# A graph-attention kernel: the last 16 tiles summed by row, the running sums scaled inside the loop, sixteen small products ahead of the spread

**Trace summary.** The page is one execution under the profiler, slowest core; times in us unless marked ns, Lnnn a source line. Parts: engine busy times, 40 slices in busy tenths (PEclk is TensorE's granted clock), DMA queues, the critical chain, the costliest instruction groups (busy, mean ns, idle before and its releaser), DMA issues.

```text
span 67.4 us, 950 instructions; the slowest of 8 cores (65.8 to 67.4 us)
## 1 busy us (share of the span) xinstructions
PE 55.7 (83%) x246; PEld 21.7 (32%) x246; DVE 52.7 (78%) x125; ACT 44.5 (66%) x116; POOL 32.6 (48%) x39
## 2 busy tenths in 40 slices
PE   2947990999995999999999799999999999993000
PEld 1324210266322243334343253322234135561000
DVE  2046459782299996998999994999999999979850
ACT  3400606190985997999995979648959999915220
POOL 5006990000000007999996990089999990212200
PEclk9999999757999999999999999999999999999955
DMA  0889999999999999999962000000000000000001
GB/s 0 166 162 181 225 161 146 129 156 153 168 144 182 153 170 146 182 168 173 156 109 58 20 0 0 0 0 0 0 5 10 0 0 0 0 0 0 27 12 44
DMA packets 2470, 5.74 MB, mean 85 GB/s; under 512 B 352, under 2 KB 1120, under 8 KB 2464
## 3 DMA queue, kind: packets, MB, share of 16 engines
q0 software_dynamic: 1152, 4.19, 40.8%
q1 hardware_dynamic: 1168, 1.34, 9.0%
q10 hardware_dynamic: 144, 0.13, 0.7%
HBM read 9.73 MB, written 0.13 MB: 146 GB/s over the span
## 4 chain that ended last, share of the span: by engine, by line
PE 36%; DVE 22%; issue 13%; DMA 10%; POOL 7%; ACT 5%; SPq 2%; DVEq 1%; POOLq 0%; ACTq 0%
PE numer L805 16%; DMA ent<-ent_rows 10%; POOL m_wall L314 7%; PE numer L826 6%; DVE m_wall L402 5%; DVE z L493 5%; ACT prob L654 3%; PE absent L760 3%; PE top L727 2%; PE numer L699 2%; DVE ent_wa L345 2%; DVE s L351 2%; DVE m_row L370 1%; SPq L284 1%; PE numer L703 1%
## 5 line engine op out<-in xcount | busy, mean ns | idle before, releaser
L314 POOL TENSOR_TENSOR m_wall<-m_row,wall 128x512 bf16<-128x512 bf16 x20 | 25.1, 1290 | 19.8 <-DVE m_row L378 15.6
L805 PE MATMUL numer<-prob,ent 128*65 128x512 f32 x52 | 24.9, 600 | 0.5 <-ACT prob L654 0.5
L654 ACT ACTIVATE prob<-z,s_bias 128x512 f32<-128x512 f32 x26 | 18.0, 718 | 3.7 <-DVE z L493 3.7
L493 DVE SCALAR_TENSOR_TENSOR z<-s1p,s_kink,m_wall 128x512 f32<-128x512 f32 x26 | 18.5, 740 | 1.1 <-POOL m_wall L314 1.0
L582 ACT ACTIVATE thermo<-steps_row,s_next 128x128 bf16<-128x128 bf16 x30 | 9.9, 390 | 2.0 <-DVE s_next L439 2.0
L805 PEld LDWEIGHTS numer<-prob,ent 128*65 128x65 f32 x52 | 6.2, 137 | 11.0 <-ACT prob L654 6.4
L760 PE MATMUL absent<-wall,thermo 128*128 128x512 bf16 x32 | 8.2, 384 | 0.0
L709 PE MATMUL turned<-ent,ones 128*128 128x512 f32 x8 | 5.8, 856 | 1.4 <-DMA ent<-ent_rows 1.4
L359 DVE TENSOR_SCALAR wall<-adj 128x2048 bf16<-128x2048 bf16 x8 | 5.8, 729 | 1.3 <-DMA adj<-adj_t 1.3
L345 DVE TENSOR_TENSOR ent_wa<-ent,aux 128x256 f32<-128x256 f32 (+3 forms) x5 | 2.9, 579 | 4.5 <-DMA ent<-ent_rows 2.4
L304 POOL DMA_DIRECT2D adj<-adj_t x8 | 4.4, 595 | 4.0 <-DMA ent<-ent_rows 4.0
(11 more groups left out here) (112 smaller groups left out, 60.2 us busy)
## 6 DMA issues: line engine op xcount, KB each, us to landing
adj<-adj_t POOLq DMA_DIRECT2D x8, 512.0 KB, 17.0
ent<-ent_rows SPq DMA_DIRECT2D x1, 325.0 KB, 6.7
ent<-ent_rows SPq DMA_DIRECT2D x1, 260.0 KB, 4.5
ent<-ent_rows SPq DMA_DIRECT2D x1, 195.0 KB, 6.7
ent<-ent_rows ACTq DMA_DIRECT2D x1, 130.0 KB, 2.1
ent<-ent_rows SPq DMA_DIRECT2D x1, 130.0 KB, 4.0
xt<-x_t SPq DMA_DIRECT2D x1, 128.0 KB, 6.6
xr<-x_rows SPq DMA_DIRECT2D x1, 128.0 KB, 2.0
```

Of the source, the lines that this page charges most:

```text
L314: nc.gpsimd.tensor_tensor(m_wall[:, t % YR, :], m_row[:, g % 2, :], tile_of(wall, t), ALU.add).then_inc(m_wall_by_pool, 1)
L493: nc.vector.scalar_tensor_tensor(out=z[:, t % ZR, :], in0=s1p[:, :], scalar=s2_kink[:, t:t + 1], in1=m_wall[:, t % YR, :], op0=ALU.max, op ...
L654: nc.scalar.activation(prob[:, t, :], z[:, t % ZR, :], ACT.Exp, bias=s2_bias[:, t:t + 1]).then_inc(prob_made, 1)
L805: mm = nc.tensor.matmul(numer[g % 2][0:FE, :], ent[:, t, :], prob[:, t, :], start=t == START[g], stop=t == START[g + 1] - 1, skip_group_ch ...
```

**Timings so far.**

| what | before |
|---|---|
| median of 3 runs | 70.23 us (69.17 to 70.9) |
| the profiled execution: its time | 69.17 us |
| the profiled execution: span of its slowest core (core 1) | 67.4 us |
| spans of all cores | 65.8 to 67.4 us |
| mean granted TensorE clock, by core | 0.948 (core 1) to 0.991 (core 3) |
| PE, DVE, ACT, POOL busy | 83%, 78%, 66%, 48% of the span |

**Computes.**

```python
def gat(item_embs, entity_embs, adj, W, a):       # 4096 x 64, 4096 x 64, 4096 x 4096
    Wh = item_embs @ W
    We = entity_embs @ W
    scores = (Wh @ a[:64, 0])[:, None] + (We @ a[64:, 0])[None, :]
    e = jnp.where(scores > 0, scores, 0.2 * scores)
    e = jnp.where(adj > 0, e, -9e15)
    attention = jax.nn.softmax(e, axis=1)
    return jax.nn.elu(attention @ entity_embs + item_embs)

out = layernorm(x + gat(x, entity_embs, adj, W, a))   # over the 64 features
```

**Patch.** Three things change together. For the tiles of the last group (16 to 31) `prob` becomes the weights, in four blocks of 128 items, and `ent` moves: the sums come out by row, as 128 x 4 x 65, so the last copies to SBUF and the last transposes are gone. The scaling of the sums of the first groups ahead of the last addition moves from VectorE, after all tiles, to ScalarE, after tile 26, and the earlier steps of it (transposes, addition, the earlier scaling, the factor) move ahead by some tiles. Sixteen products of 64 columns are put before TensorE's wait for `end`.

```diff
-RESCALE_AFTER = (-2, 3, 8, 31)
+RESCALE_AFTER = (-2, 3, 8, 24)
-TURN_AT = (7, 16, 23)
-TAKE_AT = (10, 18, 27)
+TURN_AT = (7, 16, 20)
+TAKE_AT = (10, 18, 23)
-SCALE_AFTER = (19, 23, 11)
+SCALE_AFTER = (19, 19, 26)
-TURN_END_AT = (2, 2)
-EXP_FIRST = True
+ROWS_FROM = sum(GROUPS[:-1])
+FILL_EARLY = 16
...
+        def columns(c):
+            return slice(c * FE, (c + 1) * FE)
+        def end_sums_of(n):
+            return numer[(G - 1 + n) % 2][:, 0:CH * FE].rearrange("p (c f) -> p c f", f=FE)
...
-            pool.wait_ge(last_scaled, 1)
+            pool.wait_ge(scaled_made, (G - 2) * CH)
...
-            dve.wait_ge(acc_made, G - 1)
-            dve.wait_ge(rescale_made, G - 1)
-            nc.vector.tensor_tensor(scaled[:, :, :], acc[:, :, :], rescale[:, G - 1, :].unsqueeze(2).to_broadcast([P, CH, FE]),
-                                    ALU.mult).then_inc(last_scaled, 1)
-            dve.wait_ge(sums_turned, G - 1)
-            for n in range(2):
-                dve.wait_ge(last_sums, 1)
-                nc.vector.tensor_copy(numer_sb[:, HALVES[n]], numer[(G - 1) % 2][0:FE, HALVES[n]]).then_inc(last_copied, 1)
...
             def finish_sums(n):
                 part = halves_of(n)
-                dve.wait_ge(last_turned, n + 1)
+                dve.wait_ge(last_sums, 1)
                 dve.wait_ge(uniform_added, 1)
-                nc.vector.tensor_tensor(acc[:, part, :], (turned, absent)[n][:, 0:CH * FE].rearrange("p (c f) -> p c f", f=FE)[:, part, :],
+                nc.vector.tensor_tensor(acc[:, part, :], end_sums_of(0)[:, part, :],
                                         scaled[:, part, :], ALU.add).then_inc(last_made, 1)
...
-            dve.wait_ge(last_turned, 3)
+            dve.wait_ge(last_sums, 2)
...
-                    if 2 <= g < G - 1 and t == SCALE_AFTER[g - 1]:
+                    if g >= 2 and t == SCALE_AFTER[g - 1]:
                         scale_sums(g)
...
-            if EXP_FIRST:
-                exp_half(0)
-            act.wait_ge(last_sums, 2)
-            nc.scalar.copy(numer_end[:, :], numer[G % 2][0:FE, HALVES[1]]).then_inc(end_copied, 1)
-            if not EXP_FIRST:
-                exp_half(0)
+            exp_half(0)
...
+            warm_small(FILL_EARLY)
             pe.wait_ge(end_made, 1)
...
+            def row_sums(t, bank, blocks, first, last):
+                for c in blocks:
+                    mm = nc.tensor.matmul(bank[:, columns(c)], prob[:, t, c * P:(c + 1) * P], ent[:, t, :],
+                                          start=first and c == blocks[0], stop=last, skip_group_check=True)
+                return mm
...
+                if t >= ROWS_FROM:
+                    row_sums(t, numer[g % 2], range(CH), t == START[g], False)
...
             def end_sums(n, t):
-                part = HALVES[n]
                 pe.wait_ge(prob_made, half_done(n, t))
-                mm = nc.tensor.matmul(numer[(G - 1 + n) % 2][0:FE, part], ent[:, t, :], prob[:, t, part],
-                                      start=n == 1 and t == TILES - APART, stop=t == TILES - 1, skip_group_check=True)
+                mm = row_sums(t, numer[(G - 1 + n) % 2], range(n * CH // 2, (n + 1) * CH // 2),
+                              n == 1 and t == TILES - APART, t == TILES - 1)
...
             for t in range(TILES - APART, TILES):
-                for n in range(2):
-                    if t == TILES - APART + TURN_END_AT[n]:
-                        pe.wait_ge(acc_made, G - 1)
-                        turn_end(n)
                 end_sums(1, t)
-            pe.wait_ge(low_row_made, done(G - 1))
-            turn_end(2)
```

More of the change, by code:

```diff
@@ L187, in gat_layernorm @@
         rstd = sb("rstd", [P, CH], F32)
-        numer_end = sb("numer_end", [FE, N_I // 2], F32)
         centered = sb("centered", [P, CH, F], F32)
@@ L263, in gat_layernorm @@
         last_sums = sem("last_sums")
-        last_copied = sem("last_copied")
-        last_turned = sem("last_turned")
         last_made = sem("last_made")
@@ L271, in gat_layernorm @@
         y_out_by_pool = sem("y_out_by_pool")
-        last_scaled = sem("last_scaled")
-        end_copied = sem("end_copied")
+        def columns(c):
+            return slice(c * FE, (c + 1) * FE)
+        def end_sums_of(n):
+            return numer[(G - 1 + n) % 2][:, 0:CH * FE].rearrange("p (c f) -> p c f", f=FE)
         def tile_of(buf, t, n=1):
@@ L556, in _ @@
             find_moments(0)
-            dve.wait_ge(last_turned, 3)
+            dve.wait_ge(last_sums, 2)
             dve.wait_ge(last_made, 2)
-            nc.vector.tensor_tensor(acc[:, CH // 2:CH, :], lev[:, 0:CH // 2 * FE].rearrange("p (c f) -> p c f", f=FE),
+            nc.vector.tensor_tensor(acc[:, CH // 2:CH, :], end_sums_of(1)[:, CH // 2:CH, :],
                                     acc[:, CH // 2:CH, :], ALU.add).then_inc(last_made, 1)
@@ L804, in sums @@
                 pe.wait_ge(prob_made, done(t))
[L805 to L815, removed]
-                else:
[L817 to L821, removed]
+                if t >= ROWS_FROM:
+                    row_sums(t, numer[g % 2], range(CH), t == START[g], False)
+                else:
+                    mm = nc.tensor.matmul(numer[g % 2][0:FE, :], ent[:, t, :], prob[:, t, :],
+                                          start=t == START[g], stop=t == START[g + 1] - 1, skip_group_check=True)
+                    if t == START[g + 1] - 1:
+                        mm.then_inc(sums_made, 1)
             def end_sums(n, t):
-                part = HALVES[n]
                 pe.wait_ge(prob_made, half_done(n, t))
-                mm = nc.tensor.matmul(numer[(G - 1 + n) % 2][0:FE, part], ent[:, t, :], prob[:, t, part],
-                                      start=n == 1 and t == TILES - APART, stop=t == TILES - 1, skip_group_check=True)
+                mm = row_sums(t, numer[(G - 1 + n) % 2], range(n * CH // 2, (n + 1) * CH // 2),
+                              n == 1 and t == TILES - APART, t == TILES - 1)
                 if t == TILES - 1:
```

**Outcome.** Slower: a run takes 9.7% more time than it did.

| what | before | with the change |
|---|---|---|
| median | 69.70 us (69.04 to 70.9, 4 runs) | 76.16 us (75.39 to 76.97, 4 runs) |
| ratio of the times | | 1.097, 95% interval 1.075 to 1.120 |
| cores at a mean clock under 0.88 | 0 of 152 (19 executions beside the experiments) | 16 of 32: 7, 2, 3 and 4 of 8 |
| span of such cores, median | | 73.3 us |
| span of cores at 0.962 or more, median | 66.2 us (104 of the 152) | 66.8 us |

What follows compares the result with a forecast made beforehand. ScalarE and VectorE were taken to set the pace near the end, with TensorE trailing. 70.23 - 0.2 (end) - 0.5 (start) = 69.5 us, range 68.3 to 71.2.

Steps and rivals of the forecast that it cites:

- the price of a row-summed tile: Last sixteen tiles, TensorE: eight load-and-product pairs at 0.11 us, 0.88 us a tile if loads hide, about the cost before.
- The rival named: Last sixteen tiles: f32 loads don't hide, 1.3 us a tile, TensorE alone bounds, near 73 us; slower by over 2%: 0.14.
- The end of the kernel: Last addition only 0.2 us earlier: scaling delays ScalarE's last prob to about 60.1, and VectorE's first-half moments must finish first.
- VectorE's own scaling: Near the end: this scaling and two copies on VectorE vanish into waiting.
- The start: Before the spread: sixteen products fill 0.4 to 0.9 us of TensorE's idle time; about 0.5 us gain expected.
- a chance of 40%: At the start: chance given that the clock then stays full and the first maximum comes about 1.2 us earlier.

**Why the prediction was wrong.**

It said 69.5 us, most likely no real change; the kernel takes 76.16 us.

**The step that failed** is the price of a row-summed tile (a tile whose sums come out by row, in eight pairs of a weight load and a 65-column product): "8 x 0.11 = 0.88 us a tile". As a price at full clock it was right: 24 pairs took 2.86 us, 0.112 us each, 0.90 us a tile. But it was carried through all sixteen tiles as if the clock were given. Half of the 32 traced cores had a mean clock of 0.86 or less; on the seven of them in the profiled run TensorE's granted clock fell from 1.00 to 0.50 (2.4 to 1.2 GHz) between 50 and 52.5 us. From there a pair took 0.21 us and a tile 8 x 0.21 = 1.7 us, while ScalarE needs 0.7 us for a prob. On the slowest core the last eleven tiles' worth of row sums took 18.88 us, where 11 x 0.90 = 9.9 us was priced. Of these 9 us some 7.8 reached the end: that core took 15.2 us from the first half-tile z to the last addition, one at full clock 7.4 us.

**The main cause** is this fall of TensorE's clock to half in the middle of the row sums, and in the runs it took two things together. Row sums move 65 columns in each pair of a full f32 weight load and a product, where the old form streamed 512 columns behind each load. And the change moved ScalarE's 1.05 us of scaling to tile 19, so that TensorE waits in the middle of the row sums. Row sums alone kept the clock in this stage (70.24 us, 0 of 32 cores at half). Row sums with that single move lost it (78.12 us, 30 of 40 cores, after a wait of 0.46 us in the profiled execution), and with the early moves of the transposes and the addition as well it was 77.05 us and 18 of 40 cores; the kernels without and with the single move were timed on different chips, which leaves a difference between chips open for this pair. All moves with column sums kept it (70.22 us, in ten of eleven executions), although TensorE waited 0.36 and 0.48 us there. The whole change with a 512-column product added to each tile kept it too (70.14 us, 0 of 80), and with eight one-column products in its place lost it everywhere (80.49 us, 32 of 32), though TensorE was busy without a break ahead of the fall. So in these runs being occupied did not keep the clock, and 512 more columns a tile did; whether the eight weight loads that came with the one-column products had a part was not tested. Row sums did not bring the clock back: the cores of the profiled run that fell stayed at 0.50 to their last sum. Why one core with the same sequence of work falls and its neighbour does not (core 4 of the profiled run waited 0.21 and 0.35 us and stayed at 1.00) was not settled.

The Trainium skill, "TensorE: Matmul & The Clock Gate" (Part 1: The HAM clock gate), says that the clock is gated by how busy TensorE has been recently and has a half and a full state, and it warns of idle gaps. The two levels agree with the traces here. But the fall came after waits of half a microsecond or less, and with the one-column products it came while TensorE had been busy without a break since 48 us: for a stream of small products the advice against idle gaps does not suffice here. Nor does the busy share of the products warn: it was 83% before and 86% after, while that of the weight loads went from 32% to 53%.

**The rival named** was that weight loads would not hide behind 65-column products, 1.3 us a tile and about 73 us. Its place was right and its mechanism wrong: the loads hide at full clock (0.112 us a pair). It is the clock that makes the tile cost 1.7 us. The prediction had weighed the clock at the start of the kernel, but not in the stretch whose products it changed most.

**The end of the kernel**, forecast 0.2 us earlier because ScalarE's scaling delays the last prob and the first half's moments then bind: on the core that kept its clock the stretch from the first half z (the first z of a 256-item half) to the last addition is 7.41 us against 7.70 us, 0.29 us shorter, and the last prob ends 6.01 us behind that z and not 4.78 us, right ahead of the first half's Exp. Right. But VectorE's own scaling, said to vanish into waiting, was what had to go: with the row sums alone and that scaling left on VectorE, the first addition waited 0.92 us for GpSimd's addition behind it and the stretch took 61.19 - 53.50 = 7.69 us, no less than before.

**A missed term in the loop.** The prediction has no term for the addition on VectorE that moves ahead by four tiles. It is not neutral: the add of 1536 bf16 columns behind it took 1.82 us instead of 1.04 us on every core looked at, so the first half z stood 12.8 us behind the last group's maximum and not 12.0 us. That takes up the 0.29 us and more: the cores at full clock have a median span of 66.8 us, against 66.2 us. With column sums in place of row sums and the same moves it is 1.82 us too; with the transposes and the addition back at their old tiles it is 1.04 to 1.05 us. The cause of the longer add was not tested. The Trainium skill, "SBUF — State Buffer" (SBUF: two separate sides), says of the port pair that VectorE and GpSimd share that an operation of VectorE with two inputs in SBUF and one of GpSimd lock each other out for a whole instruction. Both engines run such bf16 adds here, and 0.78 us is less than one GpSimd add (1.15 us), which agrees but proves nothing.

**The start.** Forecast: 0.5 us, because the sixteen products fill TensorE's idle time before the spread and the clock stays up. Measured alone they gave 68.86 us against 69.41 us, ratio 0.994 (0.990 to 0.998), and no core of 80 under a mean clock of 0.967, where 26 of 104 cores of the kernel before beside it were under 0.962. The mechanism was right. That the size fits is partly luck: the 0.5 us was a gain of 1.2 us weighed down by a chance of 40% that the clock stays full, and it stayed full on every core, while three cores in four had had it before.

**What to carry to other kernels.**

Before turning a product round so that many short products replace one long one, look at how many columns a tile moves (here 2 x 512 before and 8 x 65 after, in the same 0.9 us) and not only at the time of a pair. In these runs a stage of short products behind full weight loads kept its clock by itself, and lost it on most cores once a move on another engine made TensorE wait half a microsecond in its middle; TensorE then ran at half speed for the rest of the stage. Price such a stage at both clock levels, and look at the granted clock of all cores: the slowest one sets the time.

If a stage must be of that kind, a wide product without use behind each tile can be worth its time: a tile then cost 1.05 us in place of 0.90 at full clock, and the kernel went from 76.2 to 70.1 us. That repairs the change and makes no gain of it: the ratio to the kernel before is 1.009. And a few small products before a wait can pay at a place where some cores lose the clock: 0.55 us here.

**What the runs showed that was not expected.**

- TensorE's clock can fall while it is never idle: with one-column products between row sums PE was busy for all of 48 to 54 us, and the clock was 1.00 to 50 us, 0.90 over the next two and 0.50 over the two behind.
- Row sums did not bring the clock back: pairs of 0.112 us became pairs of 0.21 us, and in the profiled run no core that fell in the row sums returned to full clock before their end, although PE was busy without a break.
- Pairs of a 128 x 128 f32 weight load and a 65-column f32 product follow each other by 0.112 us at full clock, as two f32 loads of 64 x 128 in a row did in the trace before (0.29 us for both, 0.18 us for one).
- One add of 1536 bf16 columns on VectorE takes 1.04 or 1.82 us in the same loop, by where it stands against the neighbouring work.
